# Key blocks placed by the DMA queue, and a new queue order, in a gated cross-attention and feed-forward kernel

## What was changed

Instead of VectorE's casts, the queue copies seven of the eight key blocks of a round within SBUF (`place_keys`), in 12 transfers each, 84 a round. VectorE builds the block of `a = 0`, `b = 0` alone. The last block of keys is transposed and split after Q's first column tile. Q's first two weight loads go before the stores of x1, and their splits further ahead; tiles 2 and 3 of the next x are loaded into `x1`'s places, once these are stored, and their statistics, transposes and splits come earlier. The zeroing of `kb` and of `vp` is announced apart. ScalarE's order follows VectorE's; the first round's start loses its `kt(0, 3)` to the body.

```diff
+KB_DMAS = 12 * 16
...
             def load_xn(g, t):
                 if t >= 2:
-                    sp.wait_ge(xt1_done, g * 8 + (8 + 2 * (t - 2) + 2))
-                sp.dma_start(xn[:, t % 2, :], x[bass.ds(g * NB + (NB + t), 1), :, :].rearrange("o p n -> (o p) n")
+                    sp.sem_inc(passed, 1)
+                    sp.wait_ge(x1_out, g * (16 * NB) + 16 * (t - 1) + 1)
+                    sp.sem_inc(passed, 1)
+                sp.dma_start(xn[:, t, :] if t < 2 else x1[:, t - 2, :], x[bass.ds(g * NB + (NB + t), 1), :, :].rearrange("o p n -> (o p) n")
                              ).then_inc(xn_in[t % 2], 16)
+
+
+            def place_keys(g, a, b):
+                if a == 0:
+                    sp.wait_ge(kb_zero, g + 1)
+                    sp.sem_inc(passed, 1)
+                    sp.wait_ge(k_lo, g * NB + (b + 1))
+                else:
+                    sp.wait_ge(s_done, g * UNITS + (8 + 2 * b + 2))
+                keys = slice(b * P, (b + 1) * P)
+                for j in range(4):
+                    src, cols = slice(j * HD, (j + 1) * HD), slice(j * P, (j + 1) * P)
+                    sp.dma_start(kb_l[src, b, cols].bitcast(F32), kc_l[src, a, keys].bitcast(F32)).then_inc(kb_in[b], 16)
+                    for half in range(2):
+                        rows = slice(half * H2 + j % 2 * HD, half * H2 + j % 2 * HD + HD)
+                        sp.dma_start(kb_h[rows, b, cols].bitcast(F32), kc_h[src, a, keys].bitcast(F32)).then_inc(kb_in[b], 16)
 
             def body(g, last):
                 load_wc(g, 4)
+                place_keys(g, 0, 1)
                 load_wr(g, 0)
                 load_wc(g, 5)
+                place_keys(g, 0, 2)
+                place_keys(g, 0, 3)
                 load_wc(g, 6)
                 load_wr(g, 1)
                 load_wc(g, 7)
                 if not last:
                     load_wc(g, 8)
                     load_wc(g, 9)
-                for i in (2, 3, 4):
-                    load_wr(g, i)
+                place_keys(g, 1, 0)
+                place_keys(g, 1, 1)
+                load_wr(g, 2)
+                place_keys(g, 1, 2)
+                place_keys(g, 1, 3)
+                load_wr(g, 3)
+                load_wr(g, 4)
                 if last:
                     sp.wait_ge(wc_used, NG * NQ)
                     sp.wait_ge(x1_out, 16 * 8 + 1)
...
@@ -387,15 +415,18 @@
                 if not last:
                     for b in range(2, NB):
                         load_ct(g + 1, b, ctx_t[bass.ds(g * NB + (NB + b), 1), :, :].rearrange("o p n -> (o p) n"))
+                if not last:
+                    load_wc(g + 1, 0)
+                    load_wc(g + 1, 1)
                 for n, t in enumerate(LAST_ORDER if last else range(NB)):
                     sp.wait_ge(x1_add, g * YN + (2 * n + 2))
+                    if not last and n in (1, 2):
+                        load_xn(g, n + 1)
                     dst = x1d[g * NB + t] if last else x1d[bass.ds(g * NB + t, 1), :, :].rearrange("o p n -> (o p) n")
                     sp.dma_start(dst, x1[:, t, :]).then_inc(x1_out3 if last and t == NB - 1 else x1_out, 16)
                 if not last:
-                    load_xn(g, 2)
-                    load_xn(g, 3)
-                    for i in range(4):
-                        load_wc(g + 1, i)
+                    load_wc(g + 1, 2)
+                    load_wc(g + 1, 3)
 
             def load_fraw(s, c, i):
                 par = c % 2
...
                 pool.sem_inc(passed, 1)
-                for buf in (kb_h, kb_l, vp_h, vp_l):
-                    ins = nc.gpsimd.memset(buf[:, :, :].bitcast(F32) if buf in (kb_h, kb_l)
-                                           else buf[:, :, :, :].bitcast(F32), 0.0)
-                ins.then_inc(kb_zero, 1)
+                nc.gpsimd.memset(kb_h[:, :, :].bitcast(F32), 0.0)
+                nc.gpsimd.memset(kb_l[:, :, :].bitcast(F32), 0.0).then_inc(kb_zero, 1)
+                nc.gpsimd.memset(vp_h[:, :, :, :].bitcast(F32), 0.0)
...
@@ -1036,17 +1066,17 @@
                                                          q[rows, i, :].bitcast(F32), ALU.mult, ALU.subtract)
                 ins.then_inc(q_lo, 1)
 
-            def build_kb(g, a, b):
-
+
+            def build_kb(g):
+                dve.wait_ge(kb_zero, g + 1)
+                dve.wait_ge(k_lo, g * NB + 1)
                 for j in range(4):
+                    src, cols = slice(j * HD, (j + 1) * HD), slice(j * P, (j + 1) * P)
+                    nc.vector.tensor_copy(kb_l[src, 0, cols], kc_l[src, 0, 0:P].bitcast(F32))
                     for half in range(2):
                         rows = slice(half * H2 + j % 2 * HD, half * H2 + j % 2 * HD + HD)
-                        src = slice(j * HD, (j + 1) * HD)
-                        keys, cols = slice(b * P, (b + 1) * P), slice(j * P, (j + 1) * P)
-                        nc.vector.tensor_copy(kb_h[rows, b, cols], kc_h[src, a, keys].bitcast(F32))
-                        if rows == src:
-                            ins = nc.vector.tensor_copy(kb_l[rows, b, cols], kc_l[src, a, keys].bitcast(F32))
-                ins.then_inc(kb_built, 1)
+                        ins = nc.vector.tensor_copy(kb_h[rows, 0, cols], kc_h[src, 0, 0:P].bitcast(F32))
+                ins.then_inc(kb_first, 1)
 
...
@@ -1091,9 +1121,13 @@
                 nc.vector.tensor_scalar(src, src, mv[:, t, 0:1], rstd[:, t:t + 1],
                                         ALU.subtract, ALU.mult).then_inc(xn1_ready, 1)
 
+            def next_x(t):
+
+                return xn[:, t, :] if t < 2 else x1[:, t - 2, :]
+
             def stats1_next(G, t):
                 dve.wait_ge(xn_in[t % 2], (G - 1) * 32 + 16 * (t // 2 + 1))
-                stats1(G, t, xn[:, t % 2, :])
+                stats1(G, t, next_x(t))
 
             def add_attention(g, t, n):
                 dve.wait_ge(o_done, g * NB + (n + 1))
@@ -1113,11 +1147,10 @@
                 nc.vector.tensor_copy(where, mvx[:, t, :]).then_inc(mv2_ready, 1)
 
             def body(g, last):
-                dve.wait_ge(kb_zero, g + 1)
-                dve.wait_ge(k_lo, g * NB + NB)
+                build_kb(g)
+                k_out(g, 3)
+                dve.wait_ge(vp_zero, g + 1)
                 dve.wait_ge(v_lo, g * NB + NB)
-                for b in range(NB):
-                    build_kb(g, 0, b)
                 build_vp(g, 0)
                 build_vp(g, 1)
                 split_wc(g, 4)
...
@@ -1144,10 +1177,6 @@
                             build_vp(g, m + 2)
                     if 3 <= n < UNITS + 3:
                         pt_out(g, n - 3)
-                    if n in KB_STEPS:
-                        b = KB_STEPS.index(n)
-                        dve.wait_ge(s_done, g * UNITS + (8 + 2 * b + 2))
-                        build_kb(g, 1, b)
                 if last:
...
@@ -1167,33 +1196,32 @@
                     split_ct(G, 1)
                     stats1_next(G, 0)
                     stats1_next(G, 1)
-                    normalise1(G, 0, xn[:, 0, :])
-                    normalise1(G, 1, xn[:, 1, :])
+                    normalise1(G, 0, next_x(0))
+                    normalise1(G, 1, next_x(1))
                 dve.wait_ge(x1_in, g * 16 + 16)
                 if not last:
-                    for t in range(NB):
+                    for t in range(3):
                         add_attention(g, t, t)
-                if not last:
+                    stats1_next(G, 2)
+                    add_attention(g, 3, 3)
+                    stats1_next(G, 3)
+                    normalise1(G, 2, next_x(2))
+                    normalise1(G, 3, next_x(3))
                     v_out(G, 0)
                     split_ct(G, 2)
+                    split_wc(G, 0)
                     v_out(G, 1)
                     split_ct(G, 3)
                     k_out(G, 0)
                     xt_out(G, 0)
                     xt_out(G, 1)
-                    stats1_next(G, 2)
+                    split_wc(G, 1)
                     v_out(G, 2)
                     k_out(G, 1)
-                    stats1_next(G, 3)
-                    normalise1(G, 2, xn[:, 0, :])
+                    xt_out(G, 2)
+                    xt_out(G, 3)
                     v_out(G, 3)
                     k_out(G, 2)
-                    normalise1(G, 3, xn[:, 1, :])
-                    split_wc(G, 0)
-                    xt_out(G, 2)
-                    k_out(G, 3)
-                    split_wc(G, 1)
-                    xt_out(G, 3)
                     split_wc(G, 2)
                     split_wc(G, 3)
...
@@ -1449,7 +1476,17 @@
                 k, b, gi = n // 8, n % 8 // 2, n % 2
                 a, iq = k // 2, 2 * k + gi
                 pe.wait_ge(q_lo, g * NQ + (iq + 1))
-                pe.wait_ge(kb_built, g * (2 * NB) + (a * NB + b + 1))
+                if gi == 0:
+                    if a == 0 and b == 0:
+                        pe.wait_ge(kb_first, g + 1)
```

(40 more changed lines are left out.)

## The computation

```python
def attention(queries, keys, values, Wq, Wk, Wv, Wo):   # 8 key heads, 4 query heads each, width 32
    q = (queries @ Wq).reshape(b, s, 8, 4, 32)
    k = (keys @ Wk).reshape(b, s, 8, 32)
    v = (values @ Wv).reshape(b, s, 8, 32)
    attn = softmax(einsum('bqhgd,bkhd->bhgqk', q, k) / sqrt(32))
    return einsum('bhgqk,bkhd->bqhgd', attn, v).reshape(b, s, 1024) @ Wo

def ffn(x, W_gate, W_up, W_down):                       # inner width 2752
    return (silu(x @ W_gate.T) * (x @ W_up.T)) @ W_down.T

x = x + tanh(g_xattn) * attention(layernorm(x), ctx, ctx, Wq, Wk, Wv, Wo)
x = x + tanh(g_ffn) * ffn(layernorm(x), W_gate, W_up, W_down)
```

## Baseline

| | before |
|---|---|
| median of 3 runs | 2129.59 us (2128.44 to 2138.36) |
| profiled execution, its own time | 2136.56 us |
| span of its profile | 2134.8 us |
| PE busy | 2027.7 us, 95% |
| DVE busy | 1316.1 us, 62% |
| ACT busy | 918.5 us, 43% |
| mean granted TensorE clock | 0.983 |
| chain of waits, largest parts | PE 79%, DVE 11%, ACT 4%, issue 3% |

### One profiled run, no edit

How to read it: one execution, slowest core, us unless ns; L and a number is a source line. 1 busy time by engine, 2 the same in 40 slices (tenths; PEclk the granted TensorE clock), 3 DMA queues, 4 the chain that set the end, 5 groups by cost and what they waited for, 6 DMA issues and landing times.

```text
span 2134.8 us, 30150 instructions
## 1 busy us (share of the span) xinstructions
PE 2027.7 (95%) x9800; PEld 1692.9 (79%) x9800; DVE 1316.1 (62%) x2234; ACT 918.5 (43%) x2218; POOL 623.0 (29%) x473
## 2 busy tenths in 40 slices
PE   7989799988989989999999999999999999999999
PEld 5878688777868868888888887877888888888877
DVE  6886697779678876554554365566454544444555
ACT  4682486358338634333333344444333333333334
POOL 1240232123113354544445120112544445300000
PEclk9999899999999999999999999999999999999999
DMA  5104312421430322221223447574221222246666
GB/s 187 51 31 188 100 60 103 154 71 41 172 114 31 139 92 96 88 83 65 88 88 106 140 168 260 171 256 165 89 88 64 83 88 88 96 140 205 206 228 221
DMA packets 79084, 261.94 MB, mean 123 GB/s; under 512 B 8832, under 2 KB 25728, under 8 KB 73600
## 3 DMA queue, kind: packets, MB, share of 16 engines
q1 hardware_dynamic: 78976, 260.61, 35.1%
HBM read 221.25 MB, written 39.32 MB: 122 GB/s over the span
## 4 chain that ended last, share of the span: by engine, by line
PE 79%; DVE 11%; ACT 4%; issue 3%; DMA 2%; SPq 0%; POOL 0%; DVEq 0%; ACTq 0%; POOLq 0%
PE ps L1427 25%; PE ps L1429 25%; PE ps L1428 25%; DVE kb_h L1046 3%; ACT pb L732 2%; PE ps L1467 1%; DVE kb_l L1048 1%; PE ps L1458 1%; DVE nmx L1061 1%; DVE pt_l L999 1%; PE ps L1459 1%; DMA x<-in_x 1%; DMA wc_raw<-in_wc 1%; DVE xo L1328 1%; PE ps L1618 1%
## 5 line engine op out<-in xcount | busy, mean ns | idle before, releaser
L1427 PE MATMUL ps<-xop_h,w_h 128*128 128x512 f32 x1208 | 473.5, 392 | 2.7 <-issue 2.7
L1429 PE MATMUL ps<-xop_h,w_l 128*128 128x512 f32 x1208 | 471.0, 390 | 0.0
L1428 PE MATMUL ps<-xop_l,w_h 128*128 128x512 f32 x1208 | 470.9, 390 | 0.0
L1427 PE MATMUL ps<-dh,hh 128*128 128x512 f32 x672 | 266.5, 397 | 6.4 <-DVE xo L1328 5.1
L1427 PEld LDWEIGHTS ps<-xop_h,w_h 128*128 128x128 f32 x1208 | 227.6, 188 | 49.6 <-issue 3.1
L1429 PEld LDWEIGHTS ps<-xop_h,w_l 128*128 128x128 f32 x1208 | 227.3, 188 | 47.4
L1428 PEld LDWEIGHTS ps<-xop_l,w_h 128*128 128x128 f32 x1208 | 227.7, 188 | 46.5
L1428 PE MATMUL ps<-dl,hh 128*128 128x512 f32 x672 | 263.1, 392 | 0.0
L1429 PE MATMUL ps<-dh,hl 128*128 128x512 f32 x672 | 263.0, 391 | 0.0
L999 DVE TENSOR_TENSOR w_l<-fraw,w_h 128x512 fp32r<-128x512 f32 x130 | 130.2, 1002 | 213.8 <-ACT w_h L675 213.8
L574 POOL TENSOR_TENSOR pb<-pb,rinv 128x512 f32<-128x512 f32 x128 | 146.7, 1146 | 322.9 <-DVE rinv L1066 322.7
(11 more groups left out here) (159 smaller groups left out, 3948.8 us busy)
## 6 DMA issues: line engine op xcount, KB each, us to landing
dr<-in_wd SPq DMA_DIRECT2D x132, 512.0 KB, 4.2
fraw<-in_wf SPq DMA_DIRECT2D x42, 1024.0 KB, 5.3
wc_raw<-in_wc SPq DMA_DIRECT2D x44, 512.0 KB, 3.9
hd<-hb SPq DMA_DIRECT2D x42, 512.0 KB, 3.0
hr<-hd SPq DMA_DIRECT2D x84, 192.0 KB, 3.2
wr_raw<-in_wr SPq DMA_DIRECT2D x24, 512.0 KB, 3.4
x<-in_x SPq DMA_DIRECT2D x5, 2048.0 KB, 8.5
x1d<-x SPq DMA_DIRECT2D x16, 512.0 KB, 2.6
```

Source lines behind the costliest of these rows:

```text
L1427: pe.matmul(out, w_hi_, m_h, start=first, stop=False, skip_group_check=goes_on)
L1428: pe.matmul(out, w_hi_, m_l, start=False, stop=False, skip_group_check=goes_on)
L1429: return pe.matmul(out, w_lo_, m_h, start=False, stop=last, skip_group_check=goes_on)
```

## A guess before measuring

TensorE was taken to bound the kernel, so only its idle time and low-clock work could be won. Gains of 28, 17 and 14 us summed to 59, with nothing charged for transfers: 2070 us predicted, range 2052 to 2102.

## Timing with the edit

Run time went down by 2.3%.

| | before | after |
|---|---|---|
| median | 2130.84 us (4 runs) | 2083.53 us (4 runs, 2081.12 to 2086.18) |
| ratio after/before | | 0.9774, 95% interval 0.9755 to 0.9794 |
| span of the profile | 2134.8 us | 2079.5 us |
| PE busy | 2027.7 us | 2012.5 us |
| DVE busy | 1316.1 us | 1247.9 us |

The kernel is 47 us faster; 59 were summed. The two profiles lie 55 us apart, 8 more than the medians: the profiled execution of before took 2136.56 us against a median of 2130.84, and that of after 2081.12 against 2083.53.

The account below looks back on a forecast made before the run.

Parts of the forecast that it names:

- 59 were summed: Gain over the four attention rounds: 28 us start of the scores, 17 turn, 14 batch 1's casts; nothing charged for transfers.
- The start of the scores: Before the scores, TensorE's 21.0 us of waits for Q's halves behind VectorE's casts, plus 7 of low clock, go: 28 us.
- the turn: Between rounds, 10.9 us of waits for xt_l and about 1.9 us of low clock in each of three: most of 17 go.
- The middle of the scores: At batch 1's casts, VectorE is nearly always busy and TensorE idles; 3.5 us a round won, 14 us.
- Blocks have two steps or more of slack, so I charge nothing: On the queue shared with weight loads, 84 small transfers a round cost nothing, as blocks are needed steps later.
- its way to slower: Transfers hold the queue about 1 us each, delaying Q's weights and blocks; 20 us waits a round, 2150 us; slower 0.06.

## Afterwards

### Why the prediction was right, and which term of it was not

**The main cause.** The kernel went from 2130.8 to 2083.5 us mainly because VectorE no longer makes 36 of the 48 casts of key blocks that stood in front of its work on the halves of Q in each round, nor the 48 more in the middle of the scores. The rest came from the new order of the turn (the stretch between two rounds), which took away TensorE's waits for the next x. With the key transfers alone, in the old order, it took 2095.7 us: 35 of the 47 us. With the new order alone and all casts on VectorE it took 2120.8 us: 10 of the 47. The two add up to 45.

**The start of the scores and the turn (28 and 17 us foreseen).** For the start the forecast was that the scores' waits for Q's halves, 21.0 us, go, and some 7 us of low clock behind them; for the turn, 10.9 us of waits for `xt_l`, the transposed next x, and 6 of low clock. All these waits went (the one of 1.4 us for `xt_l` that is left is of the first x). So did 7.2 us of waits for the next x in the transposes, which the forecast had left out. From the zeroing of the key blocks to the first scores the four rounds took 107.3 us before and 55.3 after; 4.7 us of that are work moved ahead of the zeroing, so 47.3 us are won. Of these, 39.2 are idle time of TensorE (21.0 + 10.9 + 7.2, within 0.1) and 8.1 are less busy time for the same work: the mean clock there was 0.81 to 0.96 before and 1.00 after. That 28 + 17 = 45 comes so near to 47.3 is partly luck. The low clock behind Q's halves was sized well, but it fell not here but in the first units of the scores (mean clock 0.74, 0.75, 0.81 and 1.00 in their first 10 us, so 7.0 us lost in all). For the stretch ahead of the scores the forecast had 38 us, and the 7.2 us it left out fill most of the place.

**What the turn gave back.** The kernel with the transfers alone and the full change differ by 12 us only, though the new order won 26 us more ahead of the scores (86.1 us from zeroing to first scores with the transfers alone, 55.3 with both, less the 4.7 of moved work). Much of that was given back in the scores, 348.6 us with the transfers alone and 360.0 with both. In round 2 the scores started 13.0 us behind the first key transfer in the old turn and 10.3 us behind it in the new one, while the queue took 26 us in both until the fourth key block could be read. So the wait for that block grew from at most 0.8 us to 2.8 or 2.9 in rounds 2 to 4, with low clock behind it.

**The middle of the scores (14 us foreseen).** From first to last unit (a unit is the scores of one batch and four heads, 32 a round) the rounds fell from 364.4 to 360.0 us, 4.4 and not 14, although this stretch also held the 7 us of low clock booked with the start. (The forecast names the casts batch 1's; they are those of the second half of the key heads.) TensorE's idle time there did not fall (22.8 to 22.6 us). VectorE was busy for 283.5 us of it where it had been 322.3, and the waits for `qo_l`, Q's low part, behind its backlog fell from 17.1 to 6.7 us. But 17.6 us of waits at the first matmul of a unit took it back, nearly all for transferred blocks (9.5 named after the transfers, 5.0 after the exponentials, 3.1 "issue"), where 4.0 us had been for cast ones. With one key block returned to VectorE the same stretch took 352.9 us, and with the transfers in the old turn 348.6.

**The step that failed: "Blocks have two steps or more of slack, so I charge nothing".** The slack was counted per block; the queue's time was not added up over blocks. Each 16 KB transfer holds the queue for 0.59 us, with gaps 0.63, so a block of twelve takes 7.6 us, while two units of scores took some 5 us (in round 4, unit 4 at 595.50 us, unit 6 due at 600.35). The first transferred block is in time, the second nearly so, the third is late: 2.8 or 2.9 us in each of four rounds, and in three of them the clock falls behind the wait. Moving that one block back to VectorE took 12 us away (2071.6 us), and moving its bytes in 24 transfers cost 33 (2116.2 us). The sum of the gains was 59 us and 47 came; 12 is what this block cost. That this closes to the microsecond is luck again: 7.2 us of gain were not in the sum, and 5.8 us of waits at blocks of the second half of the heads are not in the 12.

The forecast named the mechanism as its way to slower, with about 1 us a transfer, 20 us of waiting a round and 2150 us. The issue was 0.59 us, and what came late was the fourth block and not Q's weights, so this block cost 12 us and not 80. The Trainium skill (DMA: Bandwidth & Descriptors, Rules for kernel authors) advises to merge many small transfers, since under 64 KB most of the time is overhead. The trace agrees for the queue: halving a 16 KB transfer left its issue at 0.59 us.

**The order of the queue.** That Q's first two weight loads stand ahead of the stores gave nothing: with them behind, 2081.9 us. What counted in the turn lies in the rest of the new order. The waits that went were for the next x, which points to its new places in `x1`; but that part was not tried by itself, so this is not shown.

### What to carry to other kernels

Work taken from a busy engine and given to a queue is paid there by the number of transfers: multiply the transfers by the issue time and set the running sum, block by block, beside the pace at which the blocks are read. A faster start upstream shortens the time a queue has, so slack must be counted with the new start, not the old. Of the splits tried the best lay in between: casts for the block that the queue could not deliver in time, transfers for those with room (2071.6 us with six blocks of eight on the queue, 2068.1 with five, a difference within the noise, against 2083.5 with seven and 2120.8 with none).

### What the runs showed of the hardware

- A transfer within SBUF, 32 partitions of 512 bytes, occupies SyncE's queue for 591 ns (median of 224), and one of 16 partitions for the same 0.59 us. The weight loads of Q, 512 KB each, held it for 350 ns (median of 42). The small transfers land 1.7 to 3.6 us after issue, 1.8 in the median. The Trainium skill (DMA: Bandwidth & Descriptors, Anatomy of one DMA) gives GpSimd's path a fixed cost of about 2.0 us, with about 50 ns of it for the sequencer's dispatch. No run here used that path; on SyncE's queue the landing lies near the first figure, and the issue takes twelve times the second.
- Behind a wait of 2.8 us the granted clock fell to 1.2 GHz: matmuls that came every 0.23 us came every 0.43 from 604.56 us on, after full activity up to 600.35. So it was in rounds 2, 3 and 4; in round 1 a wait of 2.9 us, until 73.17 us, left the clock at 2.4 GHz.
- The profile named the same wait for a transferred block "DMA", "ACT pb" or "issue" in different rounds. The place (unit 6 of each round) and the length (2.8 to 2.9 us) told that it was one.
